# The last expert group of a decoder layer: low parts on VectorE, residual in halves, final norm on two engines

**Profiler page.** One profiled execution on the slowest core, in us unless ns is written; L12 is line 12 of the kernel. 1 busy time (PEld: TensorE's weight loads), 2 busy tenths in 40 slices (PEclk: granted clock), 3 DMA queues, 4 the chain that ended last, 5 costly groups with the idle time before them and its releaser, 6 DMA issues.

```text
span 397.0 us, 9131 instructions
## 1 busy us (share of the span) xinstructions
PE 344.7 (87%) x3621; PEld 275.0 (69%) x3621; DVE 301.3 (76%) x669; ACT 207.5 (52%) x391; POOL 222.7 (56%) x241
## 2 busy tenths in 40 slices
PE   0498977999999999988989979869879889999991
PEld 0224666999999898987989868647547466777760
DVE  3977787785666877887778866877698988988851
ACT  3354373444635365343453465625684686786661
POOL 0447275555647166252552645466755677797891
PEclk9999999999999999999999997969998999999996
DMA  3980040000000000000000000000000010000010
GB/s 77 350 223 15 0 122 2 15 2 16 3 2 17 0 17 2 2 3 0 3 2 2 4 0 2 2 0 0 1 2 0 1 29 0 0 28 0 2 28 26
DMA packets 11853, 9.92 MB, mean 25 GB/s; under 512 B 1402, under 2 KB 10403, under 8 KB 11811
## 3 DMA queue, kind: packets, MB, share of 16 engines
q1 hardware_dynamic: 11810, 9.33, 8.2%
HBM read 8.28 MB, written 1.05 MB: 24 GB/s over the span
## 4 chain that ended last, share of the span: by engine, by line
PE 48%; DVE 29%; POOL 9%; ACT 7%; issue 3%; DMA 1%; SPq 1%; DVEq 0%; ACTq 0%; POOLq 0%
PE psum L1057 6%; PE psum L1059 5%; PE psum L1058 5%; PE psum L1319 4%; DVE cst L975 3%; POOL att_a L501 3%; PE psum L1168 3%; PE psum L1278 3%; PE psum L1169 3%; PE psum L1170 3%; PE psum L1192 3%; PE psum L1329 3%; PE psum L1076 2%; DVE v L969 2%; DVE cst L1035 2%
## 5 line engine op out<-in xcount | busy, mean ns | idle before, releaser
L461 POOL TENSOR_TENSOR parts<-nat,parts 128x512 fp32r<-128x512 f32 x48 | 61.8, 1297 | 20.6 <-ACT parts L620 14.4
L1057 PE MATMUL psum<-parts 128*128 128x256 f32 (+1 forms) x160 | 51.5, 322 | 8.1 <-ACT att_d L628 3.9
L598 ACT ACTIVATE att_d<-psum 128x512 f32<-128x512 f32 x63 | 37.6, 597 | 30.9 <-PE psum L1059 30.2
L484 POOL TENSOR_TENSOR lnst<-lnst,eps 128x1 f32<-128x1 f32 x16 | 3.0, 189 | 84.5 <-DVE lnst L996 84.5
L1058 PE MATMUL psum<-parts 128*128 128x256 f32 (+1 forms) x160 | 48.7, 305 | 0.0
L1059 PE MATMUL psum<-parts 128*128 128x256 f32 (+1 forms) x160 | 48.7, 304 | 0.0
L920 DVE TENSOR_TENSOR att_d<-psum,att_d 128x512 f32<-128x512 f32 x55 | 37.9, 689 | 11.7 <-ACT att_d L598 11.0
L1168 PE MATMUL psum<-parts 128*128 128x512 f32 x72 | 40.3, 560 | 3.5 <-DVE att_d L896 2.5
L501 POOL TENSOR_TENSOR att_a<-att_a,cst 128x1024 f32<-128x1024 f32 x16 | 30.5, 1905 | 18.1 <-DVE cst L1035 18.0
L1057 PE MATMUL psum<-x2t_hi,parts 128*128 128x512 f32 x72 | 31.4, 436 | 9.5 <-DVE v L969 2.8
L1057 PEld LDWEIGHTS psum<-parts 128*128 128x128 f32 x160 | 30.8, 192 | 12.2 <-ACT att_d L628 4.7
(11 more groups left out here) (201 smaller groups left out, 872.3 us busy)
## 6 DMA issues: line engine op xcount, KB each, us to landing
x_sb<-x SPq DMA_DIRECT2D x4, 256.0 KB, 5.6
ctx<-ctx SPq DMA_DIRECT2D x16, 64.0 KB, 1.9
out<-att_d SPq DMA_DIRECT2D x4, 256.0 KB, 2.4
att_a<-L_xattn_Wq SPq DMA_DIRECT2D x1, 512.0 KB
att_a<-L_xattn_Wkv SPq DMA_DIRECT2D x1, 512.0 KB
att_c<-L_xattn_Wkv SPq DMA_DIRECT2D x1, 512.0 KB, 6.6
bv_b<-L_xattn_bkv SPq DMA_DIRECT2D x1, 512.0 KB, 7.4
wo_sb<-L_xattn_Wo SPq DMA_DIRECT2D x1, 512.0 KB, 9.4
```

What stands on the lines that cost most here:

```text
L461: tt(in_lo[c % 3], inner_sl[c % IN_SLOTS], f32(in_hi[c % IN_SLOTS]), ALU.subtract).then_inc(pool_inlo, 1)
L598: activation(relu_sl[c % 3], bank(h_bank(g, c)), ACT.Relu).then_inc(act_relu, 1)
L1057: mm(out, w[0], v[0], start=True, stop=False)
```

**Old kernel.**

| | us |
|---|---|
| runs | 397.61, 399.50, 399.58 |
| median | 399.5 |
| the profiled execution, its own time | 398.96 |
| its span | 397.0 |
| TensorE busy | 344.7 (87%) |
| VectorE busy | 301.3 (76%) |
| GpSimd busy | 222.7 (56%) |
| ScalarE busy | 207.5 (52%) |

**Computes.**

```python
def ffn(x):                                    # x: (2048, 128)
    topk_idx, topk_w = router(x, gate_w, e_bias)
    combine = zeros((T, 32)).at[rows, topk_idx].add(topk_w)
    h = square(relu(einsum('th,eih->tei', x, up_w))) * combine[:, :, None]
    moe_out = einsum('tei,ehi->th', h, down_w)
    shared = square(relu(x @ shared_up_w.T)) @ shared_down_w.T    # 256 inner
    return moe_out + shared

x = layernorm(x + ffn(x))                      # the output
```

**Patch.** In the last group the up products of chunk 17 are issued straight after those of chunk 16. The low parts of chunks 16 and 17 of that group are computed by VectorE instead of GpSimd. In every group the residual is added in two halves, and the transposes start on the first half. In the last group tiles 2 and 3 are transposed into another bank, and VectorE normalizes them while ScalarE normalizes tiles 0 and 1. GpSimd adds epsilon ahead of negating the mean. The last store stands outside SyncE's loop.

```diff
+        DVE_LOWS = ((NG - 1, NC - 2), (NG - 1, NC - 1))
+        def fin_bank(g, j):
+            return share_bank(NG - 1, 0) if g == NG - 1 and j >= TPG // 2 else FIN
...
 SyncE
-            with sp.Fori(0, NG) as g:
+            with sp.Fori(0, NG - 1) as g:
                 sp.wait_ge(act_fin, g * TPG + TPG)
                 sp.dma_start(out_tiles[bass.ds(g, 1)].rearrange("g p j d -> (g p) j d"), fin).then_inc(out_stored, 16)
+            sp.wait_ge(act_fin, NG * TPG - TPG // 2)
+            sp.wait_ge(dve_fin, TPG // 2)
+            sp.dma_start(out_tiles[NG - 1], fin).then_inc(out_stored, 16)
...
 GpSimd
-                tt(fnm[:, :], fmv[:, :, 0], minus[:, 0:TPG], ALU.mult)
                 tt(frs[:, :], fmv[:, :, 1], eps[:, 0:TPG], ALU.add).then_inc(pool_fv, 1)
+                tt(fnm[:, :], fmv[:, :, 0], minus[:, 0:TPG], ALU.mult).then_inc(pool_fnm, 1)
                 pool.wait_ge(pool_fv, g * 2 + 1)
                 tt(frs[:, :], frs[:, :], powh[:, 0:TPG], ALU.pow).then_inc(pool_fv, 1)
                 pool.wait_ge(pool_fv, g * 2 + 2)
+                pool.wait_ge(pool_fnm, g + 1)
                 tt(fnm[:, :], fnm[:, :], frs[:, :], ALU.mult).then_inc(pool_frs, 1)
...
+                if (g, c) in DVE_LOWS:
+                    return
                 pool.wait_ge(act_inhi, g * NC + (c + 1))
...
 ScalarE
-                final_norm(NG - 1, range(TPG))
+                final_norm(NG - 1, range(TPG // 2))
...
 VectorE
-                tt(y_sb, bank(DOWN), x2t[:, bass.ds(g * TG, TG)], ALU.add).then_inc(dve_y, 1)
+                for half in (slice(0, TG // 2), slice(TG // 2, TG)):
+                    tt(y_sb[:, half], bank(DOWN)[:, half], x2t[:, g * TG:(g + 1) * TG][:, half], ALU.add).then_inc(dve_y, 1)
...
             def tail():
+                for g, c in DVE_LOWS:
+                    dve.wait_ge(act_inhi, g * NC + (c + 1))
+                    dve.wait_ge(pe_down, g * NC + (c + 1 - 3))
+                    tt(in_lo[c % 3], inner_sl[c % IN_SLOTS], f32(in_hi[c % IN_SLOTS]), ALU.subtract).then_inc(dve_inlo, 1)
                 plus_x2(NG - 1)
                 final_stats(NG - 1, range(TPG))
+                dve.wait_ge(pool_fv, 2 * NG)
+                dve.wait_ge(out_stored, NG * 16)
+                g = NG - 1
+                for j in range(TPG // 2, TPG):
+                    ts(fin[:, j, :], bank(fin_bank(g, j))[:, j * P:(j + 1) * P], fmv[:, j, 0:1], frs[:, j:j + 1], ALU.subtract, ALU.mult).then_inc(dve_fin, 1)
...
 TensorE
-                pe.wait_ge(pool_inlo, g * NC + (c + 1))
+                if (g, c) in DVE_LOWS:
+                    pe.wait_ge(dve_inlo, DVE_LOWS.index((g, c)) + 1)
+                else:
+                    pe.wait_ge(pool_inlo, g * NC + (c + 1))
                 if c == 0:
                     if g:
-                        pe.wait_ge(dve_y, g)
+                        pe.wait_ge(dve_y, 2 * g)
...
             def back_to_tokens(g):
-                pe.wait_ge(dve_y, g + 1)
                 for j in range(TPG):
-                    last = tr(bank(FIN)[:, j * P:(j + 1) * P], y_sb[:, j * P:(j + 1) * P], ident)
+                    if j % 2 == 0:
+                        pe.wait_ge(dve_y, 2 * g + j // 2 + 1)
+                    last = tr(bank(fin_bank(g, j))[:, j * P:(j + 1) * P], y_sb[:, j * P:(j + 1) * P], ident)
...
             def unit(g, c):
-                up(g, c)
+                if (g, c) != (NG - 1, NC - 1):
+                    up(g, c)
+                if (g, c) == (NG - 1, NC - 2):
+                    up(g, c + 1)
```

More of the change, by code:

```diff
@@ L240, in decoder @@
         dve_inner, act_inhi, pool_inlo, pe_down, dve_y, pe_fin, dve_fmv, pool_fv, pool_frs, act_fin = sems("dve_inner act_inhi pool_inlo pe_down dve_y pe_fin dve_fmv pool_fv pool_frs act_fin")
+        pool_fnm, dve_fin, dve_inlo = sems("pool_fnm dve_fin dve_inlo")
         def some(count):
@@ L613, in final_norm @@
                 for j in tiles:
-                    activation(fin[:, j, :], bank(FIN)[:, j * P:(j + 1) * P], ACT.Identity, scale=frs[:, j:j + 1], bias=fnm[:, j:j + 1]).then_inc(act_fin, 1)
+                    activation(fin[:, j, :], bank(fin_bank(g, j))[:, j * P:(j + 1) * P], ACT.Identity, scale=frs[:, j:j + 1], bias=fnm[:, j:j + 1]).then_inc(act_fin, 1)
             def inner_round(g, c):
@@ L900, in final_stats @@
                 for j in tiles:
-                    nc.vector.bn_stats(fst[:, j, :], bank(FIN)[:, j * P:(j + 1) * P])
+                    nc.vector.bn_stats(fst[:, j, :], bank(fin_bank(g, j))[:, j * P:(j + 1) * P])
                 dve.drain()
```

**After the run.** New time over old: 0.9934, so faster.

| | before | after |
|---|---|---|
| median, us | 398.75 (5 runs, 397.61 to 399.58) | 396.35 (5 runs, 394.99 to 396.74) |
| ratio, 95% interval | | 0.9934 [0.9907, 0.9962] |
| span of the profiled execution, us | 397.0 | 394.3 |
| its own time, us | 398.96 | 396.35 |

The change takes off 2.4 us in the medians, 0.60%. The ratio, which is taken over all runs and not from the medians, gives 0.66%, with an interval of 0.4% to 0.9%: 1.5 to 3.7 us. The forecast was 2.3 us less, at 397.2 us; the median of before had been 399.5 (three runs) when it was made.

The account below looks back on a forecast made before the run. TensorE is full until the last ten microseconds, where it waits for GpSimd's low parts of chunks 16 and 17. Gains of 1.1 + 0.3 + 0.1 + 0.7 + 0.1 = 2.3 us take 399.5 to 397.2 us, range 396.0 to 398.6.

Parts of the forecast that it names:

- Low parts: Last group: idle VectorE subtracts chunks 16 and 17 at 0.69 us each, done by about 385.2; residual starts 1.1 us earlier.
- Early up products: Last group: issuing chunk 17's up products earlier brings 0, as ScalarE is full from 381.0 to 384.4.
- GpSimd's order: Final norm: adding epsilon first lets the power (1.01 us) start 0.1 us earlier.
- Residual in halves: Last residual: halves take about 0.8 instead of 0.69 us, but half the transposes (0.66 us) goes under the second: 0.3 us.
- Final norm: Last group: epsilon first gains 0.1 us; ScalarE scaling two tiles instead of four, VectorE's two beside them, gains 0.7 us.
- Store: End of the kernel: the last store without loop registers gains 0.1 us.
- The way to slower: Earlier groups: later residuals delay each group's first down product and neighbours 0.8 to 1.5 us; end 401.7 us; slower 0.04.

**Why the prediction was right.**

**Main cause.** The time fell by 2.4 us in the median (398.75 to 396.35), and the traces place 2.1 us in the last group's tail. Half of that is GpSimd: before the change TensorE waited for it to subtract the high parts of chunks 16 and 17, 2.53 us in a row, while VectorE stood idle for 4.8 us. With nothing undone but these two subtractions, back on GpSimd, VectorE's residual add came 1.07 us later. The other large part is the final norm: with ScalarE doing all four tiles alone, its last stretch took 1.50 us instead of 0.81, and all behind it moved by 0.7 us. With both parts taken back, 0.4 us of the tail's 2.1 us and no measurable gain in the median were left (ratio 0.9993 [0.9979, 1.0007]).

**The sum, term by term.** The prediction summed 1.1 us for the low parts (the subtractions) on VectorE, 0 for the early up products of chunk 17, 0.3 for the residual in halves, 0.1 and 0.7 for the norm (epsilon first, two engines), and 0.1 for the store outside the loop. In the trace they came to 2.1 us instead of 2.3.

*Low parts, 1.1: right, 1.07 measured.* It also said what would bind next, GpSimd's subtraction for chunk 15. With that one on VectorE as well the residual came another 0.58 us earlier, so it was what bound. Under this term one duration was wrong: both subtractions were put at 0.69 us, done by 385.2. VectorE's records show 1187 and 679 ns:

```profile
L969 DVE TENSOR_TENSOR parts<-att_b,parts x2: 679/933/1187, 383.3 to 384.4; 128x512 fp32r<-128x512 f32 x2
```

(minimum, median and maximum in ns, then first and last start.) The first ran beside GpSimd's subtraction for chunk 15, which ended at 383.92. It cost nothing, because it was done at 384.47 and its product was due at 384.79, behind those of chunk 15.

*Early up products, 0: missed by 0.17 to 0.20 us, a cost.* That ScalarE is full and takes chunk 17 up no earlier was right: its relus of chunks 16 and 17 are 1.35 us apart with the products together and 1.36 us with chunk 17's in their old place. What was left out is what the swap, chunk 17's up products ahead of chunk 11's down products, pushes back. The down products of chunk 11 go behind the up products of chunk 17, and in the kernel after they end at 381.23 (380.84 and 0.39 us more):

```profile
380.39 0.39 PE L1194 MATMUL psum<-parts 128*128 128x512 f32 x1
...
380.84 0.39 PE L1196 MATMUL psum<-parts 128*128 128x512 f32 x1
```

GpSimd may subtract for chunk 14 only when those products have freed the buffer, and it starts 0.18 us later than its pace of 1.26 us would have it. With the swap alone undone, its four subtractions took 5.06 instead of 5.23 us and the residual came 0.20 us sooner.

*GpSimd's order (epsilon added ahead of negating the mean), counted only for the last norm: missed, in the other direction.* The power starts 0.3 us behind GpSimd's first operation instead of 0.43: that 0.13 us was in the sum as 0.1. But the norm of the third group stands among GpSimd's last subtractions, where it has a backlog, and there the new order gains as much again. From the first operation of that norm to the next subtraction it takes 1.66 us before and 1.54 us after:

```profile
376.49 0.19 POOL L429 TENSOR_TENSOR fnm<-fmv,minus 128x4 f32<-128x4 f32 x1
...
378.15 1.29 POOL L461 TENSOR_TENSOR parts<-att_b,parts 128x512 fp32r<-128x512 f32 x1
```

```profile
375.90 0.20 POOL L439 TENSOR_TENSOR frs<-fmv,eps 128x4 f32<-128x4 f32 x1
...
377.44 1.30 POOL L474 TENSOR_TENSOR parts<-att_b,parts 128x512 fp32r<-128x512 f32 x1
```

These 0.12 us and the 0.17 of the swap nearly cancel, which is why the stretch up to the residual still came out at 1.03 us.

*Residual in halves, 0.3: mis-sized, 0.16.* The direction was right. Part of the miss is arithmetic: half of the transposes' 0.66 us, less the 0.1 us that two halves cost more than one add, is 0.2 by the prediction's own numbers. The halves take 0.76 us, close to the 0.8 assumed, but two of the four transposes take 0.44 us, not half of 0.66: they start at 387.19, when the second half is in, and end at 387.63. Four in a row took 0.66 us, 0.22 more than two: the first two cost twice what the next two add, and cut in halves the chain pays that start twice. With the residual added whole, the way to the statistics was 1.44 us again.

*Final norm, 0.1 and 0.7: right, 0.13 and 0.69.* VectorE's two tiles end at 391.16 (390.43 and 0.73), ScalarE's at 391.52, so ScalarE still sets the end.

*Store, 0.1: right in size*; from ScalarE's last tile to the end of the span it took 2.9 us with the loop and 2.7 to 2.8 us in the seven kernels without. No run undid it alone.

**Where luck came in.** That the forecast's 2.3 us stand beside 2.4 in the median is luck to the tenth: the interval of the change reaches from 1.5 to 3.7 us, the tail holds 2.1, and what the sum left out (0.12 gained, 0.17 lost) nearly cancelled. The forecast time, 397.2, was 0.85 us too high, as it started from 399.5, the median of three runs; the median of five was 398.75.

**The way to slower.** It was that the halved residuals of the earlier groups would hold up the first down product of each group by 0.8 to 1.5 us. TensorE's one recorded wait for such a residual, at the second group's first down product, grew by 0.07 us (before, then after):

```profile
298.27 0.71 PE L1168 MATMUL psum<-parts 128*128 128x512 f32 x1 [2.51 <-DVE att_d L896]
```

```profile
297.97 0.77 PE L1194 MATMUL psum<-parts 128*128 128x512 f32 x1 [2.58 <-DVE att_d L910]
```

With the residual whole in every group the median was 396.69 us against 396.35, and up to the relu of chunk 16 that kernel had taken 380.94 us, within the 379.9 to 381.1 of all the others.

**What stays open.** By the ratios, taking back the low parts costs 2.0 us and taking back the norm 1.3, more together than the 2.6 us that the ratio gives the whole change; the traces' 1.07 and 0.7 lie within the intervals, and no median sizes the parts better. The parts of 0.1 to 0.2 us are read from traces, one execution of each kernel; no median resolves them. That GpSimd's 0.12 us in the third group's norm come from the order of its operations is read from traces and was not tried by itself, and neither was the store outside the loop.

The code holds a wait that neither the change nor a run touched. For each chunk TensorE waits for the low part ahead of all three down products, though only the third reads it (cut from the kernel before):

```python
                pe.wait_ge(pool_inlo, g * NC + (c + 1))
...
                mm(bank(DOWN), weight(NC + c, 1, 0), in_hi[c % IN_SLOTS], start=c == 0, stop=False)
                mm(bank(DOWN), weight(NC + c, 1, 1), in_hi[c % IN_SLOTS], start=False, stop=False)
                mm(bank(DOWN), weight(NC + c, 1, 0), in_lo[c % 3], start=False, stop=c == NC - 1).then_inc(pe_down, 1)
```

Where a low part is what TensorE waits for, two products could run ahead of it, at 0.23 us each by the trace. An estimate of what moving the wait would bring at one such chunk is thus up to 0.5 us; it is not shown by any run.

**What to carry to other kernels.**

In the last group of a pipelined loop look for the engine that still works through a backlog while others stand idle, and give the last pieces to an idle one; then count from the piece that stays, since it binds next. Look also at what exactly each wait holds back. Moving a block of work forward on an in-order engine pushes back the block that it overtakes: ask who waits for that one, even if the moved block itself gains nothing. A term for cutting an operation in halves needs the fixed part of the stage behind it counted twice, where that stage is cut as well.

**What the runs showed of the hardware.**

**VectorE was held while GpSimd subtracted.** The same VectorE subtraction, 128x512 with both inputs in SBUF, took 0.68 us beside an idle GpSimd and more beside a busy one, by an amount that follows the overlap:

| kernel | VectorE starts | GpSimd's subtraction ends | overlap | VectorE took | beyond 0.68 |
|---|---|---|---|---|---|
| after | 383.28 | 383.92 | 0.64 | 1.19 | 0.51 |
| after, up products of chunk 17 in their old place | 383.78 | 384.25 | 0.47 | 1.02 | 0.34 |
| after, chunk 15 subtracted by VectorE too | 383.42 | 383.59 | 0.17 | 0.72 | 0.04 |

The middle one, from the records of its line:

```profile
L969 DVE TENSOR_TENSOR parts<-att_b,parts x2: 679/847/1015, 383.8 to 384.7; 128x512 fp32r<-128x512 f32 x2
```

In all three the excess is the overlap less 0.13 us, as if VectorE stood still until shortly before GpSimd's recorded end. It is not a start behind a pause: the first two rows have the same pause of 0.70 us ahead of them and differ by 0.17 us. GpSimd, which had started first, kept its 1.29 us. VectorE's operations with one input in PSUM (L948, L934) took their 0.69 us beside GpSimd as well. The Trainium skill, page "SBUF — State Buffer", section "Who interferes with whom", states that a VectorE instruction with two SBUF inputs contends with a GpSimd instruction that reads SBUF, and that the one issued second waits until the first is done; these traces agree, but for the 0.13 us.

**GpSimd's pace is shorter than its records.** With chunk 17's up products in their old place, where none of them waits, its last four subtractions are recorded at 1.28 to 1.30 us each and take 5.06 us in a row from the first start to the last end, so they start 1.26 us apart. The Trainium skill, page "Perfetto Trace Analysis", section "Per-instruction lifecycle: what the profiler-reported window actually captures", advises timing GpSimd by the spacing of starts; here the two differ by some 0.03 us.
